# Half of the gelu roundings of the trunk moved from ScalarE to VectorE

### Which function is being tuned?

```python
x = emb[tokens] + pos_emb[:T][None]
for l in range(L):                                   # L = 4
    x = x + ssm(layernorm(x, ...), A_diag[l], B[l], C[l], D[l])   # h = a*h + u over time
    h = layernorm(x, ln2_s[l], ln2_b[l])
    h = gelu(einsum('btd,df->btf', h, w1[l]) + b1[l])             # F = 1024
    x = x + einsum('btf,fd->btd', h, w2[l]) + b2[l]
```

### What was edited?

ScalarE rounds only the even slices. For odd slices VectorE waits for gelu, rounds with a copy of its own, waits for that copy by a new semaphore and then subtracts. The counts of the semaphore of ScalarE's rounding are halved.

```diff
-                act.wait_ge(gelu_done, seen(i, k, FT, f + 1))
-                act.activation(hhi[:, f, :], hf[:, f % NH, :], ACT.Copy).then_inc(hhi_done, 1)
+                if f % 2 == 0:
+                    act.wait_ge(gelu_done, seen(i, k, FT, f + 1))
+                    act.activation(hhi[:, f, :], hf[:, f % NH, :], ACT.Copy).then_inc(hhi_done, 1)
...
             def h_low(i, k, f):
-                dve.wait_ge(hhi_done, seen(i, k, FT, f + 1))
+                if f % 2:
+                    dve.wait_ge(gelu_done, seen(i, k, FT, f + 1))
+                    dve.tensor_copy(hhi[:, f, :], hf[:, f % NH, :]).then_inc(hhi_here, 1)
+                    dve.wait_ge(hhi_here, seen(i, k, FT // 2, f // 2 + 1))
+                else:
+                    dve.wait_ge(hhi_done, seen(i, k, FT // 2, f // 2 + 1))
                 dve.tensor_tensor(hlo[:, f, :], hf[:, f % NH, :], hhi[:, f, :], ALU.subtract).then_inc(hlo_done, 1)
```

### What does the profiler show before the change?

How to read it: one execution, slowest core, us unless ns; L and a number is a source line. 1 busy time by engine, 2 the same in 40 slices (tenths; PEclk the granted TensorE clock), 3 DMA queues, 4 the chain that set the end, 5 groups by cost and what they waited for, 6 DMA issues and landing times. The chain is left out here.

```text
span 2942.8 us, 40822 instructions
## 1 busy us (share of the span) xinstructions
PE 2188.7 (74%) x15418; PEld 1343.3 (46%) x15418; DVE 1599.2 (54%) x2680; ACT 1358.7 (46%) x2326; POOL 338.9 (12%) x404
## 2 busy tenths in 40 slices
PE   2988788854688646887179991566528999999998
PEld 1556455632112221212168881344315666666665
DVE  3655465546777267771457772787644334334332
ACT  2555355523277532676056761454314445445544
POOL 3000000013000031000310004234330000000000
PEclk8999899976599865899589996677558999999999
DMA  4010102200000000000167773000010000000000
GB/s 112 1 35 1 36 1 82 68 21 0 0 1 1 1 0 0 1 1 2 51 214 235 235 225 98 6 1 1 1 30 30 30 30 29 29 1 29 30 1 30
DMA packets 117814, 124.98 MB, mean 42 GB/s; under 512 B 33352, under 2 KB 95246, under 8 KB 117518
## 3 DMA queue, kind: packets, MB, share of 16 engines
q1 hardware_dynamic: 105104, 103.83, 11.7%
q0 software_dynamic: 3840, 10.49, 1.2%
q10 hardware_dynamic: 8704, 8.39, 0.8%
HBM read 99.62 MB, written 23.07 MB: 42 GB/s over the span
## 5 line engine op out<-in xcount | busy, mean ns | idle before, releaser
L875 DVE TENSOR_REDUCE attn_qa<-attn_pair 128x1 f16<-128x1024 f32 x256 | 303.9, 1223 | 85.0 <-PE attn_pair L1024 84.3
L1284 ACT ACTIVATE moe_hf<-moe_pH,moe_b 128x512 f32<-128x512 f32 x256 | 174.1, 680 | 362.3 <-PE moe_pH L1416 362.3
L790 ACT ACTIVATE attn_arena<-attn_bank 128x512 f32<-128x512 f32 x512 | 269.1, 604 | 100.4 <-PE attn_bank L1048 99.9
L1372 DVE TENSOR_TENSOR moe_hlo<-moe_hf,moe_hhi 128x512 f16<-128x512 f32 x256 | 176.9, 691 | 193.5 <-ACT moe_hhi L1293 192.2
L1432 PE MATMUL moe_pY<-moe_e_hi,moe_hlo 128*128 128x256 f16 x1024 | 279.1, 273 | 0.0
L1429 PE MATMUL moe_pY<-moe_e_hi,moe_hhi 128*128 128x256 f16 x1024 | 279.1, 273 | 0.0
L1431 PE MATMUL moe_pY<-moe_e_lo,moe_hhi 128*128 128x256 f16 x1024 | 279.1, 273 | 0.0
L1414 PE MATMUL moe_pH<-moe_xhi,moe_e_hi 128*128 128x512 f16 x512 | 196.7, 384 | 29.6 <-issue 10.4
L1024 PE MATMUL attn_pair<-attn_kT,attn_qT 64*128 64x512 f16 x512 | 191.6, 467 | 21.5 <-DVE attn_qa L875 10.9
L1415 PE MATMUL moe_pH<-moe_xlo,moe_e_hi 128*128 128x512 f16 x512 | 196.4, 384 | 0.0
L1416 PE MATMUL moe_pH<-moe_xhi,moe_e_lo 128*128 128x512 f16 x512 | 196.2, 383 | 0.0
(11 more groups left out here) (382 smaller groups left out, 5003.9 us busy)
## 6 DMA issues: line engine op xcount, KB each, us to landing
moe_up_raw<-in_L_ffn_w_gate_proj SPq DMA_DIRECT2D x32, 512.0 KB, 5.0
moe_up_raw<-in_L_ffn_w_up_proj SPq DMA_DIRECT2D x32, 512.0 KB, 6.4
moe_dn_raw<-in_L_ffn_w_down_proj SPq DMA_DIRECT2D x32, 512.0 KB, 3.7
moe_e_raw<-in_L_ffn_W SPq DMA_DIRECT2D x16, 1024.0 KB
trunk_w_raw<-in_L_tok_w SPq DMA_DIRECT2D x10, 1024.0 KB
rows_x<-trunk_zeros SPq DMA_DIRECT2D x8, 1024.0 KB, 10.9
moe_xr<-rows_x SPq DMA_DIRECT2D x32, 256.0 KB, 6.5
rows_y<-moe_yo ACTq DMA_DIRECT2D x32, 256.0 KB, 6.0
```

The costliest lines, as they stand in the source:

```text
L790: act.activation(prob[:, n % NP, :], bank[4 + n % NS], ACT.Exp).then_inc(m["exp_done"], 1)
L875: dve.tensor_reduce(qa[:, t, h, MX, 0:1], slot(("max", u))[:], AX.XY, ALU.max, negate=True).then_inc(m["mx_done"], 1)
L1284: act.activation(hf[:, f % NH, :], pH[:, f % 2, :], ACT.Relu, scale=1.0 / WS, bias=b1[:, bass.ds(i * 2 + e, 1), f]).then_inc(m["hf_done"], 1)
L1372: dve.tensor_tensor(hlo[:, n, f, :], hf[:, f % NH, :], hhi[:, n, f, :], ALU.subtract).then_inc(m["hlo_done"], 1)
```

### How long did it take before?

| | us |
|---|---|
| median of 3 runs | 2946.42 (2945.42 to 2953.75) |
| the profiled execution | 2944.64, span 2942.8 |
| TensorE matmul busy, whole program | 2188.7 (74%) |
| VectorE busy | 1599.2 (54%) |
| ScalarE busy | 1358.7 (46%) |

### Did it help?

The changed kernel took 2955.96 us (median of 7 runs, 2954.06 to 2963.79), the kernel before, timed beside it, 2949.08 us (7 runs, 2945.42 to 2953.75): 6.9 us more. The kernel is slower, clear of the noise; whether by more or by less than 0.3% these runs do not settle.

The account below looks back on a forecast made before the run. TensorE was taken to set the pace, its larger hole ended by VectorE's scan. A 0.67 us delay over 13 groups gave 8.7 us more, with perhaps 0.2 us returned twice; forecast 2955.5 us, range 2948 to 2963.

Parts of the forecast that it names:

- VectorE and not ScalarE ends the hole: TensorE's 2.28 us hole ahead of slice 6: gelu 4 waits for the scan, which stands behind four subtractions on VectorE.
- sparing ScalarE brings nothing but a shorter tail: Trunk: the four roundings ScalarE loses end no TensorE wait; only the last group of each pass may gain 0.2 us.
- The size of the copy: VectorE copy in SBUF: 226 ns for 128 and 294 ns for 256 elements, drawn on to about 0.43 us for 512.
- the case in which nothing would change: Copy with its wait only 0.25 us: 13 groups add 2.7 us, for 2949 us; within 0.3% given 0.43.
- The delay of one group: Scan, gelu 4 and slice 6 come 0.67 us later: two copies with waits, 0.96 us, less a removed 0.29 us wait.
- The number of groups, 13: Trunk groups whose path is this one, 13 from TensorE's 26 waits of 44.8 us; the delay over them is 8.7 us.
- The tail without a scan: Last group of each pass of the loop, without a scan: a shorter tail may return some 0.2 us, twice.

### Why was the prediction right?

The main cause of the outcome: VectorE is the engine that ends TensorE's longest hole in a trunk group, because the state scan stands in its list behind the subtractions of slices 0 to 3. The change puts two copies of 0.42 us in front of that scan, and the hole grows from 2.28 to 2.82 us. Over the trunk TensorE's waits for gelu grow from 44.8 to 52.3 us, 7.5 us, less 0.4 us from a shorter tail in the last group of each pass, which has no scan; the kernel took 6.9 us longer by the medians.

- That VectorE and not ScalarE ends the hole: shown. With only the two copies of slices 1 and 3 on VectorE the kernel took 2958.3 us beside 2949.4 us of the kernel before, within the scatter as much more as with all four (ratio 1.0025, 1.0014 to 1.0037). With only those of slices 5 and 7, behind the scan, it took 2949.6 us. With all four on VectorE but slice 3's work moved behind the scan it took 2936.0 us, less than before the change. So for the hole neither the number of copies nor VectorE's load counts, only what stands ahead of the scan.
- That sparing ScalarE brings nothing but a shorter tail: right. Its copies fell from 128 to 64, and in the hidden slices its waits for TensorE rose from 12.7 to 31.6 us.
- The size of the copy, 0.43 us drawn on from copies of 128 and 256 elements: measured 0.42 us. A subtraction of the same 512 elements takes 0.69 us. The forecast named the case in which nothing would change, a copy with its wait of 0.25 us; it was 0.455 us. The Trainium skill, in "VectorE: DVE Perf Modes", the perf-mode tier table, lists a copy of f32 within SBUF at twice the rate of a two-tensor operation. The trace agrees in direction, with 0.42 against 0.69 us, a factor of 1.6, fixed costs included; the copy here reads f32 and writes f16.
- The delay of one group, 0.67 us, was a little large: 0.54 us was measured. It was two copies of 0.43 us, with 0.05 us each for the subtraction's wait for its copy, a guess that no row gave, less the 0.29 us that VectorE had waited for ScalarE's rounding. The copy with its wait adds 0.455 us from start to start (409.95 to 410.40, and 411.61 to 412.07), not 0.48, so the wait for the copy took some 0.03 us. The wait for ScalarE that goes was worth 0.37 us, not the 0.29 us that the row shows as idle: the subtractions start about every 0.605 us (three end after 1.89, and the scan starts 0.61 after the fourth) though each lasts 0.69, so the fourth could have started at 404.12 + 3 x 0.605 = 405.93 and started at 406.30. 2 x 0.455 - 0.37 = 0.54.
- The number of groups, 13, taken as half of TensorE's 26 waits: there were 14 such groups, 12 with two waits and the full 0.54 us, and two, the first with a feed-forward in each pass, with one wait each, which grew by 0.46 and 0.55 us. Hence 7.5 us where the sum said 8.7.
- The tail without a scan gave back 0.2 us twice, as allowed for.
- That 2955.5 us was forecast and 2955.96 us measured is closer than the terms deserve, and in part luck. From the 2946.42 us of the first three runs of the kernel before, the stated terms lead to 2946.4 + 8.7 - 0.4 = 2954.7 us; the other 0.8 us have no term. The forecast so added 9.1 us where 6.9 were measured by the medians (7.1 by the waits), and the kernel before, timed beside the changed one, took 2949.08 us, 2.7 us more than the start of the sum. The two errors cancelled almost fully.

What the prediction left out is the clock. It made next to no difference here: hidden matmuls busy 305.1 us before and 305.8 us after in the profiled executions, and 4 and 3 of ten intervals from one scan to the next lengthened by it. It might have: with slice 3's work behind the scan and holes of 1.75 us those matmuls took 295.8 us, and with the copies of slices 0 to 3 all on VectorE and holes of 3.28 us 323.3 us. The clock's part was then about as large as that of the holes themselves (9.3 beside 7.5 us, and 18.2 beside 20.3 us). That nothing of this kind happened in the change itself was not foreseen, and was luck.

### What carries over to other kernels?

Before work is moved from one engine to another, look for the operation on the receiving engine which ends the critical engine's wait, and count what the move puts in front of it in that engine's list. Here work behind it was free, and work ahead of it was paid in full, less the wait that it replaced, once per round of the pipeline. The better change here was the order: the scan ahead of slice 3's work made the kernel 13.3 us faster than before the change, with every added copy still in place. The new order with all roundings left on ScalarE was not run, so what the copies add to it or take from it is not shown. And a wait's worth is taken from start to start, not from the idle time in the bracket.

### What was not expected of the hardware?

- TensorE's hole can cost more than its own length. In the kernel with slice 3's work behind the scan, the holes ahead of slice 6 were 1.75 to 1.82 us, the granted clock was 1.00 behind all 12, and none of ten intervals between scans was lengthened. In the kernel before, with 2.28 to 2.34 us, 4 of 10 were lengthened, and as many with only the copies of slices 5 and 7 on VectorE and the same holes. With 2.81 to 2.88 us it was 3 of 10, both in the changed kernel and with only slices 1 and 3 on VectorE, and with 3.28 to 3.34 us (slices 0 to 3 on VectorE) 7 of 10. In such a case the clock fell from 1.00 (2.4 GHz) to a mean of 0.50 to 0.69 over the 3.5 us behind the hole (0.50 is 1.2 GHz), and the interval was 1.4 to 3.1 us longer than the shortest. The Trainium skill, in "TensorE: Matmul & The Clock Gate", part 1, says that a gate sets the clock by how busy TensorE has lately been; these traces agree (0.52 behind one hole of 2.28 us, 1.00 behind all holes of 1.75 us). Since holes of one length, 2.28 us, are followed by either clock, the hole alone does not settle it. Why the change's longer holes were not followed by a fallen clock more often than before stays open; there is one profiled execution of each kernel.
- Times of one kernel scatter by some 12 us in 2950 (the kernel before: 2944.79 to 2956.69 us in 23 runs), more than the change itself moves; one profiled execution of each would have said 19 us.
